# Second attention of a hybrid block: one selected score per column in place of two masked key tiles

## The chip, the cores and the metric

The kernel runs on one core of one Trainium2 chip. The metric is the device time of one execution in microseconds; a kernel's time is the median of its runs. Beside the times stands one profiled execution, read as a page and by views of its trace.

## The reference, cut to what matters

The input is 2 batches of 1024 tokens of 256 values. Four layers follow each other, each with a layer norm in front and added to its input: an attention with one key head, a feed-forward part with 4-bit weights, a second attention, and the same feed-forward part again. The change is in the second attention:

```python
q = rmsnorm(x @ wq.T, q_norm_w)      # 16 heads of 128
k = rmsnorm(x @ wk.T, k_norm_w)      # 4 heads of 128
v = x @ wv.T                         # 4 heads of 128
q, k = rope(q, pos), rope(k, pos)
mask = (q_idx >= k_idx) & (q_idx - k_idx < 128)
scores = where(mask, einsum('bhqd,bhkd->bhqk', q, k_rep) * scale, -inf)
out = einsum('bhqk,bhkd->bhqd', softmax(scores), v_rep) @ wo.T
```

Each group of four query heads shares a key head. A query attends to itself and the 127 tokens before it. With tiles of 128 tokens, query i of a tile sees the keys 0 to i of its own tile and the keys i + 1 to 127 of the tile before: one of the two keys in each of 128 columns.

## The kernel before, in words

Each engine has its own program, written out by hand in order, and semaphores tie them together. The second attention runs over 16 token tiles of 128 tokens, as a loop over 4 chunks of 4 tiles (`CT`, counter `u` in the chunk). While tile t is attended to, tile t + 1 is projected, normalised, roped and transposed, so that its queries and keys are ready when it starts. Keys and values of two neighbouring tiles lie in two slots (`kTb`, `vb`), used in turn.

A tile has four groups of four heads. For a group, TensorE makes scores against both slots (`scores`, L1436), 256 columns a head, in PSUM banks 4 and 5. VectorE (`maxima`, L1068) adds a mask (`window`; `first` in the first tile of a chunk, copied at the loop's head, L1054), scales by the query's root factor, writes the result to `prb` in SBUF and takes its extreme. ScalarE takes the exponentials in place with their sums (`exps`, L657). VectorE takes the reciprocal (`sums`, L1076), GpSimd multiplies (L486). One group later TensorE transposes the probabilities into banks 0 and 1 (`transpose_p`, L1120 with `prb`), four transposes for each key tile; ScalarE copies bank 0 (`prob_half`, L493) and VectorE bank 1 (L1001) to `PT`. Two matmuls with the values follow (`values`, L1399), one for each key tile, and then the output projection (`wo_part`, L1408).

Between the groups TensorE runs the projections of the next tile (`unit`, L1173 to L1175): values, keys and four groups of queries. ScalarE copies each and squares it (`projected`, L622, L624), VectorE sums the squares (`squares`, L960), ropes (`rope_k`, `rope_q`, L970 to L973) and normalises the keys (`norm_k`, L984 to L988). Queries aren't normalised themselves; `norm_q` (L993 to L995) makes their factor, which `maxima` applies. Both use a chain of small linked steps for the reciprocal root (L701 to L706). `token_tile` (L954) normalises the tile after the next one; its transposes go to bank 0 (`tokens`), and `tokens_low` (L1015) makes the low part `xT1l` from there, without which bank 0 isn't free and the next projections can't start.

In the last quarter of a tile TensorE's order is: scores of group 3; probabilities of group 2, whose transposes into bank 0 wait for `xT1l`; output part; keys and first queries transposed (`transpose_qk`, which wait for `norm_k` and the ropes by `qk_final`); values; the other queries transposed. In the second tile of each chunk VectorE also makes the layer norm's moments of four tiles. SP's queue reloads the weights of the last feed-forward part when the last `xT1l` and the last roped queries are there.

## Time and profile before

| | |
|---|---|
| median of 3 runs | 1881.46 us (1879.01 to 1883.78) |
| span of the profiled execution | 1874.4 us, mean granted TensorE clock 0.928 |
| TensorE busy | 1634.9 us, 87% |
| VectorE busy | 1212.4 us, 65% |
| ScalarE busy | 838.7 us, 45% |
| GpSimd busy | 187.3 us, 10% |

The span goes from the first to the last instruction of one profiled execution; the median of the runs is 7.1 us longer. A view by stretches gives the busy time of each engine between two points; the timelines give each instruction with its start, its duration and, in brackets, how long its engine had been idle and what released it. Records of the same line that follow each other are merged (x8).
### The profile page before, as it was taken

The numbers are of one execution on the slowest core, as the hardware profiler recorded it, in microseconds if no ns is written. First come the engines' busy times: TensorE is split into PE (matmuls) and PEld (weight loads), VectorE is DVE, ScalarE is ACT, GpSimd is POOL, SyncE is SP. The second block draws the span as 40 slices with busy tenths as digits, with TensorE's granted clock in tenths as the row PEclk, the third lists the DMA queues.
The fourth block names the chain that finished last, engine by engine and source line by source line (L and its number), as shares of the span: only waits on it lengthen the run. The fifth ranks groups of instructions, "written<-read, shape, count | busy, mean of one in ns | idle before, by whom it ended". The sixth has DMA issues, their size and how long they took to land.

```text
span 1874.4 us, 26009 instructions
## 1 busy us (share of the span) xinstructions
PE 1634.9 (87%) x8130; PEld 1222.6 (65%) x8130; DVE 1212.4 (65%) x2801; ACT 838.7 (45%) x1666; POOL 187.3 (10%) x131
## 2 busy tenths in 40 slices
PE   3349999699998999996888888888888888999998
PEld 3335554655547887884666676766666666887886
DVE  8967664376644444447788788878887877433333
ACT  5423666236662333332545545454455454333332
POOL 3220000000000000002112112112112121000000
PEclk8567999779999999997899999999999999999999
DMA  6440000000003000001000000000000003000000
GB/s 204 148 182 1 1 1 1 2 1 1 1 1 135 1 1 0 0 0 25 1 1 1 1 1 0 1 1 0 1 0 1 1 0 156 24 12 11 0 11 12
DMA packets 19958, 44.29 MB, mean 24 GB/s; under 512 B 7552, under 2 KB 17408, under 8 KB 18304
## 3 DMA queue, kind: packets, MB, share of 16 engines
q1 hardware_dynamic: 19840, 42.96, 6.2%
q8 instruction: 44, 0.72, 0.1%
q14 instruction: 74, 0.61, 0.1%
HBM read 27.23 MB, written 15.73 MB: 23 GB/s over the span
## 4 chain that ended last, share of the span: by engine, by line
PE 58%; DVE 26%; issue 9%; ACT 5%; DVEq 1%; DMA 0%; ACTq 0%; SPq 0%
PE ps L1173 11%; PE ps L1175 11%; PE ps L1174 11%; PE ps L1236 5%; PE ps L1120 4%; PE ps L1252 4%; PE ps L1265 3%; PE ps L1408 3%; DVE rot L971 3%; DVE prb L1068 2%; DVE qk L972 2%; PE ps L1399 2%; ACT prb L657 2%; DVE nmax L852 2%; DVE ssb L984 1%
## 5 line engine op out<-in xcount | busy, mean ns | idle before, releaser
L852 DVE TENSOR_REDUCE nmax<-ps 128x1 f32<-128x512 f32 (+3 forms) x304 | 192.7, 660 | 102.3 <-PE ps L1239 69.6
L922 DVE TENSOR_TENSOR prod<-gel,ps 128x512 f32<-128x512 f32 x128 | 88.0, 688 | 217.4 <-PE ps L1175 215.9
L560 ACT ACTIVATE prob<-ps 128x1024 f32<-128x1024 f32 (+1 forms) x192 | 152.1, 813 | 98.1 <-PE ps L1255 70.0
L486 POOL TENSOR_TENSOR prb<-prb,rcb 128x1024 f32<-128x1024 f32 x64 | 127.9, 1999 | 586.2 <-DVE rcb L1076 586.2
L493 ACT ACTIVATE inh<-prod 128x512 fp32r<-128x512 f32 x128 | 80.9, 632 | 215.3 <-DVE prod L922 215.3
L657 ACT ACTIVATE prb<-prb,nmb 128x256 f32<-128x256 f32 x256 | 127.0, 497 | 95.3 <-DVE nmb L1068 95.3
L1236 PE MATMUL ps<-kTa,qTa 128*128 128x512 f32 (+3 forms) x384 | 160.6, 465 | 9.4 <-DVE nmax L852 5.9
L925 DVE TENSOR_TENSOR inl<-prod,inh 128x512 fp32r<-128x512 f32 x128 | 89.2, 697 | 89.4 <-ACT inh L493 89.4
L1120 PE MATMUL ps<-ident,prb 128*128 128x128 f32 x520 | 81.0, 307 | 75.4 <-DVE xT1l L1015 73.2
L591 ACT ACTIVATE gel<-ps 128x512 f32<-128x512 f32 x128 | 76.4, 597 | 152.5 <-PE ps L1175 152.4
L1408 PE MATMUL ps<-wTb,oT 128*128 128x256 f32 x528 | 143.1, 420 | 0.7 <-ACT oT L493 0.7
L1252 PE MATMUL ps<-qTa,kTa 128*128 128x512 f32 (+3 forms) x384 | 129.5, 412 | 4.6 <-ACT prob L560 4.6
L1399 PE MATMUL ps<-PT,vb 128*128 128x512 f32 x260 | 124.1, 595 | 4.1 <-DVE PT L1001 4.1
L1120 PEld LDWEIGHTS ps<-ident,prb 128*128 128x128 f32 x520 | 69.7, 159 | 87.5 <-issue 80.3
L1436 PE MATMUL ps<-kTb,qTb 128*128 128x256 f32 x512 | 123.0, 384 | 0.0
L1408 PEld LDWEIGHTS ps<-wTb,oT 128*128 128x128 f32 x528 | 108.7, 217 | 16.3 <-ACT oT L493 1.5
L1436 PEld LDWEIGHTS ps<-kTb,qTb 128*128 128x128 f32 x512 | 97.0, 192 | 21.4 <-issue 8.0
L1252 PEld LDWEIGHTS ps<-qTa,kTa 128*128 128x128 f32 x384 | 71.4, 197 | 60.1 <-ACT prob L560 41.1
L1236 PEld LDWEIGHTS ps<-kTa,qTa 128*128 128x128 f32 x384 | 82.7, 219 | 36.6 <-DVE nmax L852 33.0
L1173 PE MATMUL ps<-xTh,wgl 128*128 128x512 f32 x256 | 103.1, 403 | 3.3 <-DVE xTl L898 3.3
L493 ACT ACTIVATE PT<-ps 128x512 f32<-128x512 f32 x65 | 38.9, 598 | 146.5 <-PE ps L1120 146.5
L1174 PE MATMUL ps<-xTl,wuh 128*128 128x512 f32 x256 | 101.6, 397 | 0.0
(203 smaller groups left out, 3683.9 us busy)
## 6 DMA issues: line engine op xcount, KB each, us to landing
wb_keep<-wTs SPq DMA_DIRECT2D x1, 5120.0 KB, 18.7
wTb<-wb_keep SPq DMA_DIRECT2D x1, 5120.0 KB, 17.8
wqr<-L_attn_b_wq SPq DMA_DIRECT2D x1, 2048.0 KB, 11.2
wor<-L_attn_b_wo SPq DMA_DIRECT2D x1, 2048.0 KB, 14.7
X<-L_attn_a_x SPq DMA_DIRECT2D x1, 2048.0 KB, 10.3
wd_keep<-wdl SPq DMA_DIRECT2D x1, 2048.0 KB, 6.3
wd_keep<-wdh SPq DMA_DIRECT2D x1, 2048.0 KB, 10.8
wlow_keep<-wgl SPq DMA_DIRECT2D x1, 2048.0 KB, 15.2
```

The costliest lines, as they stand in the source:

```text
L560: act.activation(prob[:, step % 2, 2 * v:2 * v + 2, 0:w], ps[:, 3 + 2 * v:5 + 2 * v, 0:w], ACT.Exp)\
L657: act.activation(prb[:, g % 2, h, :], prb[:, g % 2, h, :], ACT.Exp, bias=nmb[:, g % 2, h:h + 1], scale=-1.0, accum_out=rsb[:, g % 2, h:h + ...
L852: dve.tensor_reduce(nmax[:, i, half, h0:h0 + nh], ps[:, 1 + n % 2, 0:nh * w].rearrange("p (h k) -> p h k", h=nh), AX.X, ALU.max, negate=Tr ...
L1120: return pe.transpose(o, i, ident[:, :])
L1173: pe.matmul(o, ll, rh, start=start, stop=False)
L1174: pe.matmul(o, lh, rl, start=False, stop=False)
L1175: return pe.matmul(o, lh, rh, start=False, stop=stop)
L1236: last = pe.matmul(bk, qTa[:, q % 2, h, i * P:(i + 1) * P], kTa[:, half * C:half * C + w], start=True, stop=True)
L1252: last = pe.matmul(bk, kTa[:, j * P:(j + 1) * P], qTa[:, q % 2, 2 * v + h, cc * C + w0:(cc + 1) * C], start=True, stop=True)
L1399: last = pe.matmul(ps[:, 6, :], vb[:, kt, g * DB:(g + 1) * DB], PT[:, kt, :], start=kt == 0, stop=kt == 1)
L1408: last = pe.matmul(ps[:, 7, 0:E], oT[:, h, :], woT[:, h, :], start=h == 0, stop=h == HB - 1, skip_group_check=True)
L1436: last = pe.matmul(o.rearrange("p (a k) -> p a k", a=2), qTb[:, 4 * g + h, :], kTb[:, :, g, :], start=True, stop=True)
```

## The change

The scores of the own tile and of the tile before lie in the same PSUM bank. VectorE now copies, where the column is later than the query (`later`), the score of the tile before over that of the own tile, in PSUM; then it takes the maxima of 128 columns a head and multiplies them with the query's factor. ScalarE reads the scores from PSUM and writes 128 columns of probabilities, with the factor as its scale. Normalising and transposing work on 128 columns. `PT[:, 0]` holds all transposed probabilities and `PT[:, 1]` those of the tile before (a product with `earlier`); the values are p_all @ v_now + p_earlier @ (v_before - v_now), the difference made by GpSimd (`vd`). In the first tile of a chunk TensorE adds a mask to the scores of the tile before (`first`: -1e30 where a batch begins, else zero). The root factors of keys and queries are made together (`factors`), the query factor is positive, and the rope tables of the keys take in the root of 128. Scores now wait for the exponentials of the group before (banks 4 and 5), probabilities go to bank 1 alone, and the orders of VectorE and TensorE change. Fewer constants are made at the start.

```diff
-POOL_CONST = 19
+POOL_CONST = 14
+        def keys(a):
+            return ps[:, 4:6, :].rearrange("p b (h a k) -> p a (b h) k", h=2, a=2)[:, a]
...
# gpsimd, in the loop over chunks, tiles u and groups g
+                        v = prb[:, g % 2, :, :]
+                        pool.tensor_tensor(v, v, rcb[:, g % 2, :].rearrange("p (h d) -> p h d", d=1).broadcast_to([P, 4, P]),
+                                           ALU.mult).then_inc(sem("p_final"), 1)
+                        if g == 0:
+                            pool.wait_ge(sem("proj_out"), (c * CT + u) * 6 + 6)
+                            pool.tensor_tensor(vd[:, :], vb[:, 1 - u % 2, :], vb[:, u % 2, :], ALU.subtract).then_inc(sem("v_diff"), 1)
...
# scalar
-                copy(PT[:, 0, :], TP[0], "PT0")
+                copy(PT[:, 0, :], TP[1], "PT0")
...
                     def exps(g):
                         act.wait_ge(sem("nmb"), FROM + t * 4 + g + 1)
+                        act.wait_ge(sem("p_tp"), FROM + t * 4 + g)
                         for h in range(4):
-                            act.activation(prb[:, g % 2, h, :], prb[:, g % 2, h, :],
-                                           ACT.Exp, bias=nmb[:, g % 2, h:h + 1], scale=-1.0,
+                            act.activation(prb[:, g % 2, h, :], keys(u % 2)[:, h, :], ACT.Exp, bias=nmb[:, g % 2, h:h + 1],
+                                           scale=rqk[:, u % 2, 4 * g + h:4 * g + h + 1],
...
# vector
+            def factors(m, par):
+                dve.wait_ge(sem("ss"), m * 5 + 5)
+                ch.link(dve.tensor_scalar(ssb[:, :], ssb[:, :], RMS_EPS * DB, None, ALU.add))
+                rsqrt(rqk[:, par, :], ssb[:, :], rqt[:, :])
...
-            def prob_half(k):
-                dve.wait_ge(sem("p_tp"), FROM + k * 2 + 2)
-                dve.wait_ge(sem("pvb"), FROM + k)
-                dve.tensor_copy(PT[:, 1, :], TP[1]).then_inc(sem("PT1"), 1)
+            def earlier_keys(k):
+                dve.wait_ge(sem("PT0"), k + 1)
+                dve.tensor_tensor(PT[:, 1, :].rearrange("p (h q) -> p h q", h=4), PT[:, 0, :].rearrange("p (h q) -> p h q", h=4),
+                                  earlier[:, :].rearrange("p (a q) -> p a q", a=1).broadcast_to([P, 4, P]), ALU.mult)\
+                   .then_inc(sem("PT1"), 1)
...
-                ch.link(dve.tensor_copy(first[:, :], window[:, 1 - c % 2, :]))
+                dve.tensor_copy(first[:, :], edge[:, 1 - c % 2, :]).then_inc(sem("first"), 1)
...
                     def maxima(g):
-                        dve.wait_ge(sem("expb"), FROM + 4 * (t * 4 + max(0, g - 1)))
-                        dve.wait_ge(sem("p_tp"), FROM + 2 * (t * 4 + g))
                         dve.wait_ge(sem("sb_mm"), t * 4 + g + 1)
                         dve.memset(nmx[:, :], 0.0)
-                        w = window[:, 2, :] if u % 2 else window[:, 0, :] if u else first[:, :]
-                        for h in range(4):
-                            last = dve.tensor_tensor_reduce(
...
+                        now, before = keys(par), keys(1 - par)
+                        sel = later[:, :].bitcast(I32).rearrange("p (a k) -> p a k", a=1).broadcast_to([P, 4, P])
+                        ch.link(dve.copy_predicated(now, sel, before))
+                        ch.link(dve.tensor_reduce(nmx[:, :], now, AX.X, ALU.max, negate=True))
+                        dve.tensor_tensor(nmb[:, g % 2, :], nmx[:, :], rqk[:, par, 4 * g:4 * g + 4], ALU.mult).then_inc(sem("nmb"), 1)
...
                     maxima(0)
-                    prob_half(t * 4)
+                    earlier_keys(t * 4)
+                    token_tile(c * CT + (u + 2), (c * CT + (u + 2)) % TILES, u % 2)
                     sums(0)
-                    token_tile(c * CT + (u + 2), (c * CT + (u + 2)) % TILES, u % 2)
...
                     squares(m, 0)
+                    rope_k(x)
                     maxima(1)
-                    prob_half(t * 4 + 1)
-                    rope_k(x)
+                    earlier_keys(t * 4 + 1)
                     squares(m, 1)
                     sums(1)
                     residual(t, (t + TILES) % (TILES + 1))
-                    norm_k(m)
                     squares(m, 2)
+                    rope_q(x, 0)
                     maxima(2)
-                    prob_half(t * 4 + 2)
+                    earlier_keys(t * 4 + 2)
                     squares(m, 3)
                     sums(2)
-                    rope_q(x, 0)
+                    squares(m, 4)
+                    factors(m, (u + 1) % 2)
+                    norm_k((u + 1) % 2)
                     tokens_low(c * CT + (u + 2), u % 2)
-                    squares(m, 4)
                     maxima(3)
-                    prob_half(t * 4 + 3)
+                    earlier_keys(t * 4 + 3)
                     rope_q(x, 1)
                     sums(3)
-                    norm_q(m, (u + 1) % 2)
...
# tensor
-                pe.wait_ge(sem("qk_final"), m * 3 + (1, 2, 2, 3, 3)[n])
+                pe.wait_ge(sem("qk_final"), m * 3 + (2, 1, 1, 3, 3)[n])
...
+            def transpose_p(k, g):
                 pe.wait_ge(sem("p_final"), FROM + k)
+                for h in range(4):
+                    last = tp(TP[1][:, h * P:(h + 1) * P], prb[:, g % 2, h, :])
+                last.then_inc(sem("p_tp"), 1)
+            def values(k, g, par):
                 pe.wait_ge(sem("oT"), FROM + k)
+                pe.wait_ge(sem("PT0"), k + 1)
+                pe.matmul(ps[:, 6, :], vb[:, par, g * DB:(g + 1) * DB], PT[:, 0, :], start=True, stop=False)
+                pe.wait_ge(sem("PT1"), k + 1)
+                last = pe.matmul(ps[:, 6, :], vd[:, g * DB:(g + 1) * DB], PT[:, 1, :], start=False, stop=True)
...
                     def scores(g):
                         pe.wait_ge(sem("qkT"), t * 5 + g + 2)
-                        pe.wait_ge(sem("nmb"), FROM + k + g)
+                        pe.wait_ge(sem("expb"), FROM + 4 * (k + g))
...
+                            if u == 0:
+                                if g == 0 and h == 0:
+                                    pe.wait_ge(sem("first"), c + 1)
+                                last = pe.matmul(o[:, 1, :], identb[:, :], first[:, :], start=False, stop=True, skip_group_check=True)
...
                     unit(5, 4, nx)
-                    pe.wait_ge(sem("PT0"), k + 3)
+                    pe.wait_ge(sem("qkT"), t * 5 + 5)
                     tokens(c * CT + (u + 2), u % 2)
-                    values(k + 2, 1)
+                    values(k + 2, 1, u % 2)
                     scores(3)
-                    transpose_p(k + 3, 2, [("xT1l", c * CT + (u + 3)), ("PT1", k + 3)])
+                    pe.wait_ge(sem("PT0"), k + 3)
+                    transpose_p(k + 3, 2)
                     wo_part(k + 3, 1)
-                    pe.wait_ge(sem("PT0"), k + 4)
+                    pe.wait_ge(sem("xT1l"), c * CT + (u + 3))
                     transpose_qk(m, 0)
-                    pe.wait_ge(sem("PT1"), k + 4)
+                    pe.wait_ge(sem("PT0"), k + 4)
                     transpose_qk(m, 1)
-                    values(k + 3, 2)
+                    values(k + 3, 2, u % 2)
                     for n in (2, 3, 4):
                         transpose_qk(m, n)
```

## Rows read from the trace of the kernel before

**Rows 1.** The page, part 1: busy us of each engine, share of the span, instructions.

```profile
PE 1634.9 (87%) x8130; PEld 1222.6 (65%) x8130; DVE 1212.4 (65%) x2801; ACT 838.7 (45%) x1666; POOL 187.3 (10%) x131
```

**Rows 2.** Stretches, one per tile: from:to, length, busy us (instructions) by engine, PEclk, DMA.

```profile
1065.40:1107.70 42.30, 37.25 (x171) 28.58 (x171) 33.39 (x85) 22.86 (x58) 7.85 (x4) 0.96 0.00 1
1107.70:1151.50 43.80, 37.59 (x173) 28.64 (x171) 38.74 (x115) 21.35 (x58) 8.14 (x5) 0.96 0.00 0
1151.50:1193.00 41.50, 36.71 (x173) 28.61 (x171) 34.28 (x90) 21.70 (x58) 7.83 (x4) 0.96 0.00 0
1193.00:1236.10 43.10, 38.31 (x173) 29.61 (x172) 35.93 (x98) 21.74 (x58) 8.16 (x5) 0.92 0.00 0
...
sum 688.50, PE 604.16 PEld 465.65 DVE 570.43 ACT 351.54 POOL 127.95; mean PE 37.76 PEld 29.10 DVE 35.65 ACT 21.97 POOL 8.00
```

**Rows 3.** Timeline of TensorE, third tile: start, us, engine, line, operation, count, [idle <-releaser].

```profile
1161.84 1.89 PE L1436 MATMUL ps<-kTb,qTb 128*128 128x256 f32 x8
1163.57 1.04 PE L1120 MATMUL ps<-ident,prb 128*128 128x128 f32 x8
1164.44 1.89 PE L1408 MATMUL ps<-wTb,oT 128*128 128x256 f32 x8
...
1167.55 1.88 PE L1399 MATMUL ps<-PT,vb 128*128 128x512 f32 x4
...
1184.71 1.94 PE L1120 MATMUL ps<-ident,prb 128*128 128x128 f32 x8 [4.49 <-DVE xT1l L1015]
```

**Rows 4.** A stretch behind the gap of rows 3, columns as in rows 2.

```profile
1184.00:1186.00 2.00, 1.29 (x6) 1.32 (x7) 2.00 (x9) 0.17 (x1) 0.00 (x0) 0.51 0.01 4
```

**Rows 5.** Timeline of TensorE, first projections of the second attention.

```profile
872.93 0.47 PE L1173 MATMUL ps<-wqTh,xT1l 128*128 128x512 f32 x1 [2.48 <-ACT sqb L624]
...
873.93 0.63 PE L1173 MATMUL ps<-wqTh,xT1l 128*128 128x512 f32 x1
```

**Rows 6.** Timeline of VectorE, third tile.

```profile
1161.81 0.69 DVE L960 TENSOR_REDUCE ssb<-sqb 128x4 f32<-128x512 f32 x1 [1.39 <-ACT sqb L624]
...
1166.00 0.42 DVE L970 TENSOR_TENSOR rot<-qk,tabs 128x256 f32<-128x256 f32 x1
...
1168.44 0.69 DVE L960 TENSOR_REDUCE ssb<-sqb 128x4 f32<-128x512 f32 x1
...
1174.65 0.48 DVE L1068 CUSTOM_DVE_ANT_0 prb<-ps,window,rq 128x256 f32<-128x256 f32 x1
...
1176.26 0.68 DVE L1001 COPY PT<-ps 128x512 f32<-128x512 f32 x1
...
1179.22 2.38 DVE L971 TENSOR_TENSOR rot<-qk,tabs 128x512 f32<-128x512 f32 x1
...
1181.74 1.22 DVE L972 TENSOR_TENSOR qk<-qk,tabs 128x1024 f32<-128x1024 f32 x1
...
1187.30 0.68 DVE L970 TENSOR_TENSOR rot<-qk,tabs 128x512 f32<-128x512 f32 x1
...
1191.02 0.17 DVE L1076 RECIPROCAL rcb<-rsb 128x4 f32<-128x4 f32 x1
```

**Rows 7.** Timeline of ScalarE, third tile.

```profile
1176.38 0.51 ACT L657 ACTIVATE prb<-prb,nmb 128x256 f32<-128x256 f32 x1 [2.75 <-DVE nmb L1068]
...
1178.36 0.58 ACT L622 ACTIVATE qk<-ps 128x512 f32<-128x512 f32 x1
```

**Rows 8.** Timeline of GpSimd, third tile.

```profile
1178.75 2.31 POOL L486 TENSOR_TENSOR prb<-prb,rcb 128x1024 f32<-128x1024 f32 x1 [7.56 <-DVE rcb L1076]
```

**Rows 9.** Timeline of VectorE, turn of the chunk loop.

```profile
1240.40 0.23 DVE L1054 COPY first<-window 128x256 bf16 x1 [3.36 <-issue]
```

**Rows 10.** Groups by line: operation, shape, count | busy us, mean ns | idle us before.

```profile
L852 DVE TENSOR_REDUCE nmax<-ps 128x4 f32<-128x512 f32 x16 | 11.1, 692 | 22.3 <-PE ps L1239 22.3
...
L704 DVE TENSOR_TENSOR rqt<-rq 128x16 f32<-128x16 f32 x48 | 8.4, 175 | 1.6
...
L560 ACT ACTIVATE prob<-ps 128x256 f32<-128x256 f32 x32 | 11.5, 382 | 9.0 <-PE ps L1255 9.0
```

127 lines of the change are left out of this document (58 added, 69 removed).

## The prediction

> **What bounds the kernel now.** I read the page's busy shares first, then the stretches of the second attention tile by tile, then the timelines of TensorE, VectorE, ScalarE and GpSimd over one tile. TensorE is busy 87% of the span [rows 1], so the question is where it isn't. The second attention takes 688.5 us for 16 token tiles, 172.1 per loop iteration (chunk) of four; one chunk's tiles take 42.3, 43.8, 41.5 and 43.1 us [rows 2]. I work with its third tile, the plainest. There TensorE runs almost without a break except once: 4.49 us in front of the last transposes of the probabilities, which wait for the low token parts `xT1l` (L1015) because both use PSUM bank 0 [rows 3]. After that gap the granted clock is 0.51, the lower of its two levels (1.2 and 2.4 GHz) [rows 4], and eight transposes take 1.94 us, not 1.04 [rows 3]. A tile's mean clock of 0.96 is 3.3 us at the lower level, up to 1.7 us lost; 0.92 is twice that [rows 2]. So 41.5 - 4.5 - 1.7 = 35.3 us is what TensorE needs by itself; VectorE's order sets the rest. In rows 6 the reader is to see that VectorE comes late to the low parts because a rope step took 2.38 us in place of 0.68, and that it stood so while GpSimd normalised the probabilities for 2.31 us [rows 8].
>
> **The change part by part.**
>
> **TensorE.** Four of the eight transposes per group go: eight take 0.87 us start to start [rows 3], so 0.43 a group, 1.7 a tile. The two value matmuls stay two. TensorE alone then needs 33.6 us a tile. The wait for `xT1l` moves behind the last transposes and the output part (0.43 + 1.73 us of work, the latter of the scores' shape, 1161.84 to 1163.57 in rows 3).
>
> **VectorE per group.** Four masked reductions took 1.61 us (1174.65 to 1176.26) [rows 6]. Now there are a selection of 512 columns from PSUM to PSUM, which no row shows, a reduction of 512 (0.69) and a multiply of four columns (0.17, as the small steps) [rows 10]. Nearest to the selection are the 512-column copy out of PSUM, 0.68 us, and an operation of 1024 columns, 1.22 us [rows 6]. It has 512 columns: I take 0.69 and keep 0 below (the whole step cannot cost less than its reduction) and 1.22 above. The step is 0.69 + 0.69 + 0.17 and two links of 0.04 (what the small steps idle): 1.65 us, as before. The earlier tile's probabilities are a product of 512 columns in SBUF (0.69) in place of a copy (0.68). It waits for ScalarE's copy, and everything on VectorE queues behind it; that copy needs 0.43 + 0.6 us and two starts after the scores, about 1.2, and the 1.65 us of maxima cover it; were they shorter, the difference would be a stall.
>
> **VectorE per tile.** One of two reciprocal-root chains goes: twelve links at 0.21 us (8.4 busy and 1.6 idle over 48 [rows 10]), 2.5 us. The normalisation of keys now comes behind all 20 sums, in front of `xT1l`.
>
> **ScalarE.** Four exponentials take 1.98 us a group (1176.38 to 1178.36) [rows 7]. With half the columns, from PSUM, they take at least 4 x 0.38, what 256 columns from PSUM without a sum take [rows 10], and at most 1.98: 1.53 to 1.98, I take 1.75. The Trainium skill, "ScalarE: Activation LUTs", What ACT_TABLE_LOAD costs, says that each operand of one value per partition adds about 93 ns; the scale becomes one, and by that four cost 0.37 us more, some 12 us in all over two groups a tile on the path. No row has both operands.
>
> **Banks.** The scores of the next group now wait for the exponentials, not for the maxima. In the walk below the tightest is the fourth: TensorE arrives at 25.5, the third exponentials end at 25.3. Behind it TensorE has 1.1 us of slack, so I cost it at nothing.
>
> **GpSimd.** Normalising halves (1.0 to 2.0 us; nobody waits). A subtraction of values (`vd`, 512 columns, about 1 us) is added and waits for ScalarE's copy of the values; the next normalising is queued behind it but is due some 7 us later. It is in time for the second group's values at 15 us. SP's reloads for the last stage hang on the last `xT1l` and queries; they move with them, at most 1 us is lost once.
>
> **The lock.** The 2.38 us step and the 2.31 us of GpSimd start and end together [rows 6, 8]; the changed order puts such steps of VectorE behind sums whose normalising is over, so I charge no stall; where one comes it is as long as GpSimd's step, 1 us here. The Trainium skill, "SBUF — State Buffer", Who interferes with whom, says that a VectorE operation with two SBUF inputs and a GpSimd one that reads SBUF exclude each other for a whole instruction. By that the new subtraction may hold up the moments in the second tile of a chunk by up to 1 us, 4 us in all; the rows above agree with it.
>
> **The walk of the third tile**, from its first score. Before, VectorE began the key sums at 10.3 (1161.81 against 1151.5 [rows 2, 6]); with 0.43 less transposing 9.9. Then, with durations of rows 6, 7 and those above: sums 0.69, key rope 2.44 (1166.00 to 1168.44) to 13.0; maxima 1.65; exponentials 1.75; ScalarE's copy and square 1.06 (two of 0.58, 0.1 shared); sums 0.69; query rope 3.72 (1187.30 to 1191.02) to 21.9; maxima 1.65, exponentials 1.75, copy and square 1.06, sums 0.69 to 27.0; root chain 2.5, key normalising 0.69, `xT1l` 0.42 to 30.6; maxima 1.65, product 0.69, query rope 3.72 to 36.7; eight transposes 0.87: 37.6. TensorE came to its gap at 28.7 (1184.71 less 4.49 [rows 3]); less three times 0.43, plus 0.43 and 1.73, it is ready for `xT1l` at 29.5 and waits 1.1, then in pieces for the product and the last rope, together 4 us. VectorE's chain, with ScalarE in it twice, is what is late next; that is why only 0.43 of the 1.7 us of transposing counts.
>
> The fourth tile is the same. The second has the moments (2.3 us longer than the third now [rows 2]), which move into VectorE's 4 us of idling ahead of the key sums: 38.1. In the first, TensorE now waits in its first scores for `first`, a copy at the head of VectorE's loop. VectorE idles 3.36 us at the turn of the loop [rows 9]; from its end at 36.8 the copy is there at 40.4, TensorE at 38.0: 2.4 lost, and 0.3 for extra mask matmuls of 128 columns: 40.3. A chunk: 40.3 + 38.1 + 2 x 37.6 = 153.6. The clock: it fell behind 4.49 us of idling, and behind 2.48 us too, where matmuls of 0.47 us are 0.63 a little later [rows 5]; the new gaps are shorter but close together. Between 0 and 1.7 us a tile I take 0.9, and 1.7 in the first: 158.0. Against 172.1 that is 14.1 a chunk, 56 us. The profiled span is 1874.4, the median of the runs 1881.5; the 7.1 us around the span stay: 1825 us.
>
> **Rivals.** First, VectorE's chain is shorter: exponentials at 1.53 save 0.44 a tile, the clock holds (4.4 a chunk), and neighbouring operations without a link overlap by some 0.08 us each, eight on the chain: 158.0 - 1.8 - 4.4 - 2.6 = 149.2, 92 us off, 1790. For it: TensorE's floor of 33.6 is far below. Second, the clock falls for twice as long in every tile, as in the 0.92 tiles of rows 2: 3.4 each is 167.2, 20 us off, 1861. For it: the gaps, and the stop at `first` right behind the last one. Third, slower: the selection. Three stand on the chain of each tile (the first is hidden), so the forecast's 3.5 us a tile are gone when one takes 0.69 + 3.5 / 3 = 1.86 us; at 2.4, twice the 1024-column row, it adds 5.1 a tile: 82 - 56 = 26 slower, 1907. Against it: every 512-column row of VectorE that no one held up is near 0.69. Fourth, the change doesn't shorten what it names: transposing and GpSimd's time are hidden anyway, only the order counts; that is the forecast already: without the 0.43 a tile it would be 49 of its 56 us, 1832.
>
> **How the numbers follow.** Forecast 0.57, first rival 0.16, second 0.13, third 0.14 (of it 0.05 within 0.3%, 0.09 slower). 0.3%, some 6 us, is about what a measurement of this kernel can tell from no change. Faster is 0.57 + 0.16 + 0.13 = 0.86. Low end: most of the first rival, 1793. High end: selection at 1.22 (+6.4 a chunk over 153.6), the clock at 1.7 a tile (+6.8), 1 for the lock: 167.8, 17 us off, 1865.
>
> **What would show it.** Right: tiles of 38 to 40 us; the 4.49 us gap replaced by pieces under 2 us, the last released by the query rope; rope steps and chain starts without 2 us records; selections near 0.7 us; each chunk's first scores waiting for `first` about 2.4 us. Wrong: a selection well over 1 us, a wait of TensorE for the exponentials or for the products over 1 us, the gap for `xT1l` still at 4 us, or VectorE idle while TensorE runs through.

## The result, and the profile of the changed kernel

The changed kernel takes 1820.8 us (median of four runs) against 1880.2 us, a ratio of 0.967 [0.964, 0.970]; a second series gave 1819.2 against 1878.2, 0.967 [0.965, 0.970]. The forecast was 1825 us. So the time is right. The experiments show that the reason was right in its main part (a chain of VectorE sets a tile) and wrong in its account of where the gain comes from: mostly from the halved work and not from VectorE's order.

Part 1 of the changed kernel's page: VectorE has lost 141 us of busy time, GpSimd 42, TensorE only 28.

```profile
span 1820.4 us, 24815 instructions
PE 1607.0 (88%) x7934; PEld 1178.3 (65%) x7934; DVE 1071.6 (59%) x2260; ACT 820.4 (45%) x1666; POOL 145.5 (8%) x143
```

The four tiles of the second chunk, each from its first scores to the next tile's, with the busy time of each engine and the granted clock (to be read beside [rows 2]):

```profile
core 0: us, PE busy (x) PEld busy (x) DVE busy (x) ACT busy (x) POOL busy (x), PEclk, DMA share, GB/s
1054.38:1093.88 39.50, 36.42 (x172) 26.23 (x171) 25.87 (x58) 22.11 (x59) 5.62 (x6) 0.99 0.00 1
1093.88:1135.12 41.24, 36.82 (x155) 26.73 (x155) 30.49 (x80) 20.45 (x57) 5.46 (x5) 0.96 0.00 1
1135.12:1173.77 38.65, 35.30 (x155) 26.18 (x155) 25.58 (x57) 20.20 (x57) 5.31 (x5) 0.97 0.00 0
1173.77:1211.34 37.57, 34.22 (x157) 25.43 (x155) 25.57 (x57) 20.45 (x58) 5.46 (x6) 1.00 0.00 0
sum 156.96, PE 142.75 PEld 104.58 DVE 107.50 ACT 83.22 POOL 21.84; mean PE 35.69 PEld 26.14 DVE 26.88 ACT 20.81 POOL 5.46
```

A chunk takes 157.0 us. The fourth tile runs at the full clock and is the plainest. TensorE's timeline in it shows three gaps (in brackets: us idle, and who ended it) where [rows 3] had one of 4.49 us:

```profile
1173.77 1.89 PE L1449 MATMUL ps<-kTb,qTb 128*128 128x256 f32 x8
...
1204.56 1.09 PE L1135 MATMUL ps<-ident,qk 128*128 128x128 f32 x8 [1.23 <-DVE xT1l L1031]
...
1208.41 0.66 PE L1135 MATMUL ps<-ident,qk 128*128 128x128 f32 x4 [0.66 <-ACT kTb L512]
1210.41 1.09 PE L1135 MATMUL ps<-ident,qk 128*128 128x128 f32 x8 [1.35 <-DVE qk L993]
1211.34 0.60 PE L1449 MATMUL ps<-kTb,qTb 128*128 128x256 f32 x2
```

VectorE in the same tile, at the points that the prediction's walk named (key sums, selection of the second group, second rope step, fifth sums, key normalising, low token parts, last rope step). The rope step L991, 2.38 us in [rows 6], is 0.68:

```profile
1183.57 0.69 DVE L980 TENSOR_REDUCE ssb<-sqb 128x4 f32<-128x512 f32 x1 [4.13 <-ACT sqb L643]
...
1186.64 0.70 DVE L1084 COPY_PREDICATED ps<-later,ps 128x512 f32<-128x512 int32 x1 [0.15 <-DVE qk L993]
...
1192.37 0.68 DVE L991 TENSOR_TENSOR rot<-qk,tabs 128x512 f32<-128x512 f32 x1
...
1200.13 0.69 DVE L980 TENSOR_REDUCE ssb<-sqb 128x4 f32<-128x512 f32 x1 [0.80 <-ACT sqb L643]
...
1203.40 0.69 DVE L1010 TENSOR_TENSOR qk<-qk,rqk 128x512 f32<-128x512 f32 x1
1204.01 0.42 DVE L1031 TENSOR_TENSOR xT1l<-ps,xT1h 128x256 fp32r<-128x256 f32 x1
...
1209.06 1.22 DVE L993 TENSOR_TENSOR qk<-qk,rot 128x1024 f32<-128x1024 f32 x1
```

What left VectorE is best seen in groups over the whole second attention: busy time and mean ns behind the bar. Before, one group per held step (the tokens' normalising, the key chain's first link, the roots' first shift, a rope step):

```profile
L971 DVE TENSOR_TENSOR rot<-qk,tabs 128x512 f32<-128x512 f32 (+1 forms) x48 | 55.8, 1162 | 0.0
L701 DVE TENSOR_SCALAR rqt<-ssb 128x4 int32<-128x4 int32 (+1 forms) x32 | 33.3, 1039 | 1.1
L954 DVE TENSOR_SCALAR xn<-X,mean,rstd 128x256 f32 x16 | 32.2, 2013 | 1.8 <-issue 0.7
L984 DVE TENSOR_SCALAR ssb<-ssb 128x4 f32<-128x4 f32 x16 | 28.4, 1775 | 0.0
```

Changed, the same rope step and the tokens' normalising, with the selection:

```profile
L1084 DVE COPY_PREDICATED ps<-later,ps 128x512 f32<-128x512 int32 x64 | 44.1, 690 | 59.7 <-issue 58.1 <-DVE qk L993 1.5
L991 DVE TENSOR_TENSOR rot<-qk,tabs 128x512 f32<-128x512 f32 (+1 forms) x48 | 28.6, 596 | 0.0
L974 DVE TENSOR_SCALAR xn<-X,mean,rstd 128x256 f32 x16 | 6.5, 408 | 0.0
```

An operation on four columns took 1.775 us before, and a rope step of 0.6 us on average 1.16. Each tile had four steps that stood still while GpSimd normalised, in the third tile some 6.6 us of VectorE (1.6 each for `xn` and the key link, 1.7 for the step of [rows 6], 1.7 for the shift on 16 columns). All four are gone. The question is which of them were on the path, and whether they went because the order changed or because GpSimd's work was halved.

The times below are medians, and "the stretch" is the second attention from its first scores to the second gate matmul behind it, in the profiled execution: 698.1 us before, 638.8 and 638.6 us in two profiles of the changed kernel.

| kernel | median us | stretch us | tiles of the 2nd chunk us |
|---|---|---|---|
| before | 1878 to 1880 | 698.1 | 42.3, 43.8, 41.5, 43.0 |
| changed | 1819.2 | 638.6 | 39.7, 41.2, 38.6, 37.6 |
| `tp_eight` | 1817.8 | 635.8 | 39.6, 39.5, 38.0, 38.3 |
| `sel_twice` | 1849.1 | 670.0 | 41.5, 42.4, 40.0, 40.9 |
| `before_order` | 1866.8 | 687.8 | 45.2, 44.0, 40.5, 40.1 |
| `two_roots` | 1840.8 | 660.4 | 47.2, 41.2, 37.6, 37.6 |
| `old_order` | 1838.7 | 659.2 | 46.8, 39.2, 38.2, 39.8 |
| `old_order_first` | 1817.0 | 634.8 | 40.0, 39.2, 38.0, 38.3 |
| `first_early` | 1809.8 | 627.3 | 38.0, 39.5, 37.6, 37.6 |
| `moments_split` | 1805.8 | 624.2 | 39.2, 39.0, 37.6, 37.6 |
| `vd_four` | 1809.2 | 624.5 | 39.8, 39.4, 37.6, 37.6 |
| `roots_in_gaps` | 1792.5 | 617.1 | 43.6, 37.6, 35.8, 35.5 |
| `all_three` | 1771.0 | 590.3 | 37.2, 35.7, 36.4, 35.5 |

### The profile page after: what moved, and what is told of

The parts are those of the page before. It is cut to its first block, busy times and chain, and to the rows that moved or that the text cites. A ratio compares the mean times of both kernels' runs of the same rounds, so it can differ in the third digit from the quotient of the medians.

```text
span 1820.4 us, 24815 instructions
## 1 busy us (share of the span) xinstructions
PE 1607.0 (88%) x7934; PEld 1178.3 (65%) x7934; DVE 1071.6 (59%) x2260; ACT 820.4 (45%) x1666; POOL 145.5 (8%) x143
## 4 chain that ended last, share of the span: by engine, by line
PE 57%; DVE 26%; issue 8%; ACT 7%; DVEq 1%; DMA 0%; ACTq 0%; SPq 0%
PE ps L1188 11%; PE ps L1190 11%; PE ps L1189 11%; PE ps L1251 5%; PE ps L1267 4%; PE ps L1280 4%; PE ps L1135 3%; ACT prb L677 3%; DVE qk L992 3%; DVE nmx L1085 2%; DVE ps L1084 2%; DVE nmax L872 2%; DVE rot L990 2%; ACT sqb L643 1%; DVE rot L991 1%
## 5 line engine op out<-in xcount | busy, mean ns | idle before, releaser
L677 ACT ACTIVATE prb<-ps,nmb,rqk 128x128 f32<-128x128 f32 x256 | 113.9, 455 | 131.8 <-DVE nmb L1086 131.8
L1449 PE MATMUL ps<-kTb,qTb 128*128 128x256 f32 x512 | 137.0, 407 | 0.7 <-ACT prb L677 0.7
L1421 PE MATMUL ps<-wTb,oT 128*128 128x256 f32 x528 | 125.0, 380 | 0.7 <-ACT oT L512 0.7
L501 POOL TENSOR_TENSOR prb<-prb,rcb 128x512 f32<-128x512 f32 x64 | 66.7, 1043 | 545.5 <-DVE rcb L1091 545.5
L1251 PEld LDWEIGHTS ps<-kTa,qTa 128*128 128x128 f32 x384 | 85.0, 225 | 36.4 <-DVE nmax L872 32.8
L1135 PE MATMUL ps<-ident,qk 128*128 128x128 f32 x340 | 54.3, 305 | 60.8 <-DVE qk L993 21.6
L1421 PEld LDWEIGHTS ps<-wTb,oT 128*128 128x128 f32 x528 | 95.2, 190 | 11.7 <-ACT oT L512 1.5
L1190 PE MATMUL ps<-xTh,wgh 128*128 128x512 f32 x256 | 102.0, 398 | 0.0
L1189 PE MATMUL ps<-xTl,wgh 128*128 128x512 f32 x256 | 101.6, 397 | 0.0
L1188 PE MATMUL ps<-xTh,wul 128*128 128x512 f32 x256 | 101.5, 396 | 0.0
```

Of the source, the lines that this page charges most:

```text
L677: act.activation(prb[:, g % 2, h, :], keys(u % 2)[:, h, :], ACT.Exp, bias=nmb[:, g % 2, h:h + 1], scale=rqk[:, u % 2, 4 * g + h:4 * g + h ...
L1135: return pe.transpose(o, i, ident[:, :])
L1188: pe.matmul(o, ll, rh, start=start, stop=False)
L1189: pe.matmul(o, lh, rl, start=False, stop=False)
L1190: return pe.matmul(o, lh, rh, start=False, stop=stop)
L1251: last = pe.matmul(bk, qTa[:, q % 2, h, i * P:(i + 1) * P], kTa[:, half * C:half * C + w], start=True, stop=True)
```

## Experiments

**TensorE's share: `tp_eight`.** Changed kernel, each group's transposes twice:

```
-                for h in range(4):
+                for h in (0, 1, 2, 3, 0, 1, 2, 3):
                     last = tp(TP[1][:, h * P:(h + 1) * P], prb[:, g % 2, h, :])
```

> Each group's four transposes of probabilities are issued twice, so TensorE gets back the 0.43 us per group that the change took away. Theory: only the group at the head of a tile, ahead of the key sums, counts, since behind them VectorE's chain is later than TensorE: 0.43 us a tile, about 7 us, 1827 us. The groups' other 1.3 us a tile go into the gaps of TensorE (1.23, 0.66 and 1.35 us in the fourth tile). Rival, TensorE's work sets the tile: 1.7 us a tile, 28 us, 1848 us. That the extra work fills gaps and the clock holds better could give back up to 1 us a tile: not below 1811 us.

1817.8 us, 0.968 [0.966, 0.969] of before: no slower than the changed kernel. The windows of its second and fourth tile:

```profile
1087.01:1126.49 39.48, 36.32 (x172) 27.09 (x171) 30.59 (x80) 20.34 (x58) 5.46 (x6) 1.00 0.00 1
1164.52:1202.83 38.31, 36.18 (x172) 27.54 (x171) 25.63 (x57) 20.87 (x58) 5.61 (x6) 0.99 0.00 0
```

The plain tiles of this kernel, most of them at 38.03 us, are 0.45 longer than the changed kernel's 37.57: one of the four 0.43 counts, as the walk said. The second is 1.8 shorter, because its granted clock is 1.00 and not 0.96. So the extra work partly fills TensorE's gaps (in the plain tiles its wait for `xT1l` is gone), and the higher clock of the second and third tiles pays for the rest. TensorE's 28 us less are worth nothing in this kernel.

**The chain: `sel_twice`.** Changed kernel, each selection issued twice:

```
                         ch.link(dve.copy_predicated(now, sel, before))
+                        dve.memset(nmx[:, :], 0.0)
+                        ch.link(dve.copy_predicated(now, sel, before))
```

> The selection is issued twice per group (the second changes nothing). Theory: a tile is set by the chain of VectorE and ScalarE from the key sums to the last query rope, and three of its four selections (groups 2 to 4) stand on it. One more costs 0.69 + 0.04 us, and about 0.06 for the small memset between the two. Group 2's is partly eaten by the 0.36 us that VectorE idles in front of the third sums, so 1.8 to 2.4 us a tile, 29 to 38 us in all: about 1849 to 1859 us beside 1820 for the changed kernel, and still faster than the kernel before. Rival, TensorE's work sets the tile: under 0.5 us a tile, below 1828 us. Rival, the selection holds other engines too (its operands lie in PSUM banks that TensorE and ScalarE use): above 3 us a tile, over 1868 us.

1849.1 us, 0.985 [0.983, 0.986] of before, 30 us over the changed kernel; the stretch grows by 31.4 us, 2.0 a tile, and the second chunk's third tile is 40.03 us. That is the lower end of the expected range. VectorE's chain sets the tile.

**Order or halved work: `before_order`.** The kernel before, three moves:

```
                     prob_half(t * 4)
-                    sums(0)
                     token_tile(c * CT + (u + 2), (c * CT + (u + 2)) % TILES, u % 2)
+                    sums(0)
...
+                    rope_k(x)
                     maxima(1)
                     prob_half(t * 4 + 1)
-                    rope_k(x)
...
+                    rope_q(x, 0)
                     maxima(2)
                     prob_half(t * 4 + 2)
                     squares(m, 3)
                     sums(2)
-                    rope_q(x, 0)
```

> The kernel before with nothing but three moves on VectorE: tokens normalised ahead of the first reciprocals, key rope ahead of the second maxima, first query rope ahead of the third maxima, as in the changed kernel; still 256 columns, masked reductions, two root chains. Walked as in the prediction with this kernel's own durations (exponentials 1.98, key chain and normalising 3.3 ahead of the third sums): key sums 10.3, second maxima end 15.1, third sums 21.8, query rope 25.5, third maxima 27.1, fifth sums 30.8, low token parts 31.3 instead of 33.1, last rope 37.6. So about 38.5 us a tile instead of 41.5: if the order counts, 30 to 50 us faster than the kernel before, 1830 to 1850 us. If the halved columns count, within 10 us of it.

1866.8 us, 0.993 [0.992, 0.995]: 12 us faster, not 30 to 50, and a little over the 10 of the other expectation. In its third tile (TensorE's wait, then two lines of VectorE) the rope step is no longer held, but the key chain's first link still is (1.66 us, on four columns), the low parts now wait for ScalarE's `xT1h`, and TensorE's values wait for the copy into `PT`:

```profile
1181.62 1.12 PE L1399 MATMUL ps<-PT,vb 128*128 128x512 f32 x2 [2.99 <-DVE PT L1001]
```

```profile
1170.35 1.66 DVE L984 TENSOR_SCALAR ssb<-ssb 128x4 f32<-128x4 f32 x1
1184.33 0.42 DVE L1015 TENSOR_TENSOR xT1l<-ps,xT1h 128x256 fp32r<-128x256 f32 x1 [1.05 <-ACT xT1h L493]
```

My walk for this kernel (last rope at 37.6 us) had neither; it ends at 39.4 (38.18 + 1.22 us from the tile's first scores). By these moves two of the four held steps are free (0.40 us for the tokens' normalising, 0.68 for the rope step), and two stay held (means of 1.65 and 1.80 us for the key link and the shift). Part of what VectorE gains is lost again on TensorE: the copy into `PT` now stands behind the query rope, and the scores of group 3 behind the values that wait for it. This run is not the whole new order with the old work: the key chain stays ahead of the third sums, and TensorE's order and banks are those of before.

**The other way round: `old_order`.** The changed kernel with VectorE's steps in the order of before and two root chains again:

```
+                    sums(0)
                     token_tile(c * CT + (u + 2), (c * CT + (u + 2)) % TILES, u % 2)
-                    sums(0)
...
-                    rope_k(x)
                     maxima(1)
                     earlier_keys(t * 4 + 1)
+                    rope_k(x)
...
+                    key_factors(m, (u + 1) % 2)
+                    norm_k((u + 1) % 2)
                     squares(m, 2)
-                    rope_q(x, 0)
...
                     sums(2)
-                    squares(m, 4)
-                    factors(m, (u + 1) % 2)
-                    norm_k((u + 1) % 2)
+                    rope_q(x, 0)
                     tokens_low(c * CT + (u + 2), u % 2)
+                    squares(m, 4)
...
                     sums(3)
+                    query_factors(m, (u + 1) % 2)
```

> The selected columns stay, VectorE's order is that of the kernel before: tokens normalised behind the first reciprocals, key rope behind the second maxima, the first query rope and the low token parts ahead of the fifth sums, key factors and query factors in two chains of twelve links, the first ahead of the third sums and the second at the end of the tile. Theory (the order carries most of the gain, the halved work little): within 25 us of the kernel before, 1855 to 1885 us; the query rope is held by GpSimd again, but by 1.04 us of normalising instead of 2.3, and the gap in front of the last key transposes comes back. Rival (the halved columns carry the gain): within 12 us of the changed kernel, 1808 to 1832 us.

1838.7 us, 0.979 [0.976, 0.981]: 41 us faster than before, 20 slower than the changed kernel, between the two expectations and below the one I had held. The tiles say why. First and third tile of the second chunk:

```profile
1050.24:1097.08 46.84, 38.41 (x172) 27.43 (x171) 30.57 (x71) 21.82 (x59) 5.87 (x6) 0.93 0.00 1
...
1136.24:1174.48 38.24, 34.41 (x156) 25.73 (x155) 30.55 (x71) 20.89 (x58) 6.02 (x6) 0.99 0.00 0
```

In the third tile VectorE's two held steps are these, the first with GpSimd's normalising beside it. The normalising beside the second is 1.46 us instead of the 2.31 of [rows 8]:

```profile
1153.46 1.04 POOL L501 TENSOR_TENSOR prb<-prb,rcb 128x512 f32<-128x512 f32 x1 [7.55 <-DVE rcb L1098]
...
1153.61 0.92 DVE L1004 TENSOR_SCALAR ssb<-ssb 128x4 f32<-128x4 f32 x1
...
1162.24 1.53 DVE L991 TENSOR_TENSOR rot<-qk,tabs 128x512 f32<-128x512 f32 x1
```

The first held step and its normalising in the third tile of before:

```profile
1169.29 1.90 POOL L486 TENSOR_TENSOR prb<-prb,rcb 128x1024 f32<-128x1024 f32 x1 [9.03 <-DVE rcb L1076]
...
1169.44 1.77 DVE L984 TENSOR_SCALAR ssb<-ssb 128x4 f32<-128x4 f32 x1
```

In both kernels VectorE's step ends within 0.03 us of GpSimd's: at 1171.21 and 1171.19 before, at 1154.53 and 1154.50 here. Half the columns on GpSimd, half the hold. Against the third tile of before, VectorE's order is the same and its last rope ends at 36.94 us of the tile, not 39.60. Of these 2.66 us, 0.85 are the first held step (1.77 to 0.92), 0.85 the second (2.38 to 1.53), 0.5 the earlier key sums (9.79 against 10.31), the other 0.4 the exponentials and small things. The 0.5 is about the 0.43 us of the four transposes that are gone at the tile's head. TensorE's new order has no visible part in the rest: from the key sums to the last rope VectorE waits for TensorE once in either kernel, for the second group's scores (1.29 us before, 1.31 here). The tile is 3.3 us shorter; the last 0.6 lie behind the rope, among TensorE's last transposes, and no run parts its order from its clock there. The loss against the changed kernel lies, in sum, in the first tiles (the other three of the second chunk take 117.2 us, 117.5 there), with one wait of TensorE in each of three chunks:

```profile
1056.24 0.29 PE L1461 MATMUL ps<-first,identb 128*128 128x128 bf16 x1 [5.41 <-DVE first L1078]
```

**`two_roots`.** Only the merging of the root chains undone (`key_factors` and `norm_k` ahead of `squares(m, 2)`, `query_factors` behind `sums(3)`).

> Only the merging of the two reciprocal-root chains is undone: twelve links for the keys and their normalising ahead of the third sums, twelve for the queries at the end of the tile. If a chain taken away is worth its 2.5 us wherever it stood (the term of the sum), this kernel is about 40 us slower than the changed one, 1860 us. By the trace of the changed kernel I expect less: at the tile's end VectorE idles 2.9 us waiting for scores, so the query chain is hidden there; the key chain puts maxima, exponentials and fifth sums 3.0 us later, while the 3.3 us of factors behind the fifth sums are gone: the low token parts come 0.2 us earlier, the last rope at the same time, and TensorE waits some 3 us for the third exponentials instead of for the low parts. So 0 to 1 us a tile, 1815 to 1838 us.

1840.8 us, 0.979 [0.978, 0.981], 21.6 over the changed kernel: 3 us above my upper end, half the sum's 40. Third and fourth tile are 37.6 us, as long as with one chain: on the path the second chain costs nothing there. The loss is again the first tile (47.2 us in three chunks). VectorE at the turn of the loop, from the last link of the query chain:

```profile
1056.50 0.17 DVE L726 SCALAR_TENSOR_TENSOR rqk<-rqt,rqk 128x16 f32<-128x16 f32 x1
1060.24 0.20 DVE L1078 COPY first<-edge 128x128 bf16 x1 [3.57 <-issue]
```

TensorE had begun this chunk's scores at 1054.40 and waited 5.50 us; after it, two score matmuls take 1.17 us instead of 0.65. The query chain was hidden before because nobody waited for VectorE there; the change itself made TensorE wait, by the mask `first`.

**`old_order_first`.** `old_order` with `first` written in the chunk before:

```
+            dve.tensor_copy(first[:, :], edge[:, 1, :]).then_inc(sem("first"), 1)
             with dve.Fori(0, CHUNKS) as c:
-                dve.tensor_copy(first[:, :], edge[:, 1 - c % 2, :]).then_inc(sem("first"), 1)
...
+                    if u == 1:
+                        dve.tensor_copy(first[:, :], edge[:, c % 2, :]).then_inc(sem("first"), 1)
                     residual(t, (t + TILES) % (TILES + 1))
```

> The selected columns with VectorE's old order, and `first` written in the second tile of the chunk before instead of at the head of the loop. In the old order alone three of the four chunks have a first tile of 46.6 to 46.8 us, of which TensorE waits 5.4 us for `first`, which stands behind the queries' root chain and the turn of the loop; the other tiles take 39.2, 38.2 and 39.8 us, in sum what they take in the changed kernel (41.2, 38.7, 37.6). If that wait is all that the old order costs, the first tiles fall to 38.5 to 40.5 us and the kernel to 1812 to 1822 us, level with the changed kernel: then the halved work is the gain, and the order only avoids a wait that the change itself brought in. If the order is worth something in every tile, the kernel stays over 1830 us.

1817.0 us, 0.968 [0.966, 0.969]: level with the changed kernel, and 7 us behind `first_early` below, which has the new order and the same early mask. So VectorE's order, with the merged chain, is worth some 7 us of the 68 between the kernel before and `first_early`. The halved work carries the rest, together with TensorE's new order and banks, which stayed in all of these kernels and were never undone by themselves; by the third tile of `old_order` they are 0.6 of its 3.3 us at most. What the new order saves in held steps (1.6 us in that tile) it loses in good part in waits for ScalarE: in the changed kernel's fourth tile VectorE waits 0.74 us ahead of the second reciprocals, 0.37 ahead of the third sums and 0.80 ahead of the fifth, where the old order has other work at hand and one pause of 1.31 us ahead of the second maxima. The last rope ends at 36.5 us of the tile instead of 36.9.

**What the changed kernel still loses.** The changed kernel again, and three small edits beside it.

> The changed kernel itself, beside the two small edits that follow: 1810 to 1825 us. Its second attention should repeat (tiles of 39.5, 41.2, 38.7, 37.6 us within 0.3 us). The first attention, which the change leaves alone, took some 5 us longer in the profiled execution of the changed kernel than in that of the kernel before, between 400 and 582 us at a granted clock of 0.94 instead of 0.99. If that comes from the code it is there again; if the clock differs from execution to execution, the stretch moves by several us between profiles of the same code.

1819.2 us; the tiles repeat within 0.2 us. The first attention's stretch from 400 to 582 us has a granted clock of 0.97 here, 0.94 in the first profile, 0.98 or 0.99 in those of `tp_eight`, `sel_twice`, `old_order` and `all_three`, whose code is the same up to there. The second attention begins between 891.7 and 898.6 us in the profiles of these kernels. That is the clock from one execution to the next and not the change; it blurs a comparison of two profiled spans by some 7 us.

`vd_four`: GpSimd's subtraction on four columns.

```
-    pool.tensor_tensor(vd[:, :], vb[:, 1 - u % 2, :], vb[:, u % 2, :], ALU.subtract)
+    pool.tensor_tensor(vd[:, 0:4], vb[:, 1 - u % 2, 0:4], vb[:, u % 2, 0:4], ALU.subtract)
```

> GpSimd's subtraction of values covers 4 columns instead of 512 (the output lacks the earlier tile's other differences): its 1.29 us go nearly to nothing. By the reading that it held one step of the moments (1.23 us instead of 0.16), that step falls to 0.16 in each chunk's second tile, which gets 1.0 to 1.1 us shorter: about 4 us in all, and no other tile changes by over 0.2 us. If the long step has another cause, it stays.

1809.2 us, 10 us off where I expected 4. In the changed kernel this step of the moments and GpSimd's subtraction stand side by side in the second tile:

```profile
1103.54 1.23 DVE L724 TENSOR_TENSOR rtmp<-ryy 128x4 f32<-128x4 f32 x1
```

```profile
1103.46 1.29 POOL L506 TENSOR_TENSOR vd<-vb 128x512 f32<-128x512 f32 x1 [1.58 <-ACT vb L512]
```

and in `vd_four` the step is back at its length:

```profile
1097.14 0.17 DVE L724 TENSOR_TENSOR rtmp<-ryy 128x4 f32<-128x4 f32 x1
```

So the hold is shown. The second tiles fall from 41.2 to 38.4 or 39.4 to 39.8 us: 1.1 is the step, and where the clock stays at 1.00 another 1.7 comes back. The third tiles, which the edit doesn't touch and which I expected to move by 0.2 us at most, fall too, from 38.65 to 37.59 in the second chunk: their granted clock is 1.00 instead of 0.97.

`moments_split`: the moments' statistics and means (part 0) stay, their reciprocal root (part 1) moves to the third tile.

```
-                        moments((c + (CHUNKS - 1)) % CHUNKS)
+                        moments((c + (CHUNKS - 1)) % CHUNKS, 0)
+                    if u == 2:
+                        moments((c + (CHUNKS - 1)) % CHUNKS, 1)
```

> The moments of a chunk's second tile are cut in two: statistics and means stay in the second tile, the eleven links of the reciprocal root move to the same place in the third. Theory: the second tile is 2.6 us longer than the third because its moments (5.7 us) end after the key sums could start, 1.07 us of it held by GpSimd's subtraction; VectorE idles 4.1 us at that place in the third. So the second tile falls from 41.2 to between 38.3 and 39.2 us, the third stays: 8 to 12 us in all. Rival, the second tile is long for its clock alone (scores 3.09 us instead of 1.89): it falls by under 0.7 us, under 3 us in all.

1805.8 us, 0.962 [0.961, 0.963]: 13 us off, a little over the range. Second tiles take 37.6 us in two chunks and 39.0 to 39.2 in the other two, where the clock is lower; the third, 38.65 in the changed kernel, is at 37.6 in three chunks although the root has moved there.

`first_early`: the edit of `old_order_first` in the changed kernel.

> `first` is written in the second tile of the chunk before, not at the head of the loop. By the prediction's term this is worth 2.4 us a chunk, 10 us in all. By the trace of the changed kernel TensorE waits 0.82 to 1.0 us for it, and VectorE's own turn of the loop (2 us of idling) lies beside it and is no longer seen by TensorE: 0.8 to 1.3 us a chunk, 3 to 5 us in all, and the wait for the first scores is gone from TensorE's line.

1809.8 us, 9 us off where I expected 3 to 5. The first tile falls from 39.5 to 38.0 in the three chunks that had the wait; the rest is the clock of second and third tiles (1.00 in two of these chunks). The first two windows of its second chunk:

```profile
1050.19:1088.16 37.97, 35.76 (x172) 25.82 (x171) 25.67 (x57) 21.71 (x59) 5.45 (x6) 1.00 0.00 1
1088.16:1127.68 39.52, 35.00 (x156) 25.27 (x155) 30.69 (x81) 20.31 (x58) 5.45 (x6) 1.00 0.00 1
```

The three edits together take the second tile apart: 37.6 us plain, some 0.8 of moments that do not fit, 1.1 held by the subtraction, 1.7 of clock (39.5 against 41.2, the same instructions but for the copy of `first`).

**A faster kernel: `roots_in_gaps` and `all_three`.** The fourth tile of the changed kernel shows where VectorE idles: 4.13 us ahead of the key sums, shorter pauses ahead of the later sums, and some 3 us for the next scores. The merged chain stands where it doesn't idle. So two chains again, the keys' in three pieces (`some(steps, n)` issues its next n links):

```
                     squares(m, 1)
+                    some(steps, 4)
                     sums(1)
                     residual(t, (t + TILES) % (TILES + 1))
+                    some(steps, 1)
                     squares(m, 2)
...
                     squares(m, 3)
+                    some(steps, 7)
                     sums(2)
                     squares(m, 4)
-                    factors(m, (u + 1) % 2)
-                    norm_k((u + 1) % 2)
                     tokens_low(c * CT + (u + 2), u % 2)
+                    norm_k((u + 1) % 2)
...
                     sums(3)
+                    query_factors(m, (u + 1) % 2)
```

> The changed kernel with two root chains again, but placed where VectorE idles: the keys' twelve links in three pieces (4 behind the second sums, 1 ahead of the third, 7 behind the fourth), the queries' twelve at the end of the tile, the key normalising behind the low token parts. If VectorE's chain sets the tile, the low token parts come 2.9 us earlier and the last rope 2.2 us earlier; TensorE's wait for the low parts is gone. 1.8 to 2.4 us a tile, 29 to 38 us: 1782 to 1792 us, though it issues 13 instructions more per tile. If the number of VectorE's instructions counts and not their place, it is slower than the changed kernel by up to 40 us.

1792.5 us, 0.956 [0.954, 0.957], 27 us under the changed kernel, just short of the expected gain; third and fourth tile are 35.8 and 35.5 us, 2.05 less in the fourth. But three first tiles are 43.6 to 44.5 us, with 5.2 to 5.3 us of TensorE's wait for `first`, as in `two_roots`. With the mask early and the moments cut in two as well:

> Root chains in the gaps, moments cut in two and `first` written early, together. If the three act in different places, their gains add: 29 to 38 us, 8 to 12 and 3 to 5, so 1767 to 1782 us. If the second tile's end is set by TensorE once the root chains have moved (its floor is 33.6 us and the gaps are gone), the moments give less: 1775 to 1790 us.

1771.0 us, 0.942 [0.941, 0.944]: 48 us under the changed kernel, 108 under before, inside the first range. Its second chunk:

```profile
1041.83:1079.02 37.19, 35.38 (x172) 25.98 (x171) 28.60 (x70) 21.87 (x59) 5.41 (x6) 1.00 0.00 1
1079.02:1114.70 35.68, 34.20 (x157) 25.52 (x156) 30.62 (x83) 20.57 (x58) 5.47 (x6) 1.00 0.00 0
1114.70:1151.08 36.38, 34.21 (x156) 25.50 (x155) 32.10 (x81) 20.56 (x58) 5.45 (x6) 1.00 0.00 0
1151.08:1186.60 35.52, 34.19 (x156) 25.52 (x155) 28.53 (x70) 20.56 (x58) 5.46 (x6) 1.00 0.00 0
sum 144.77, PE 137.97 PEld 102.53 DVE 119.86 ACT 83.57 POOL 21.78; mean PE 34.49 PEld 25.63 DVE 29.96 ACT 20.89 POOL 5.45
```

VectorE is busy 12 us more per chunk than in the changed kernel, and the chunk is 12 us shorter. The clock is 1.00 throughout. TensorE's busy time is 34.2 of 35.5 us: here the tile is nearly TensorE's own.

## Why the prediction was right, and where it was not

**The walk held.** In the fourth tile the key sums begin at 9.80 us (walked: 9.9), the key rope ends at 12.7 (13.0), the query rope at 21.9 (21.9), the fifth sums at 27.1 (27.0), `xT1l` at 30.7 (30.6), the last rope at 36.5 (36.7), the tile at 37.57 (37.6). Its durations did too: selection 0.69 (64 of them), the step of maxima 1.61 (1.65, though its terms add to 1.63), four exponentials 1.76 (1.75), product 0.68, GpSimd 1.04 and 1.29. `sel_twice` shows that the chain is the path and that one more link costs its length. TensorE's wait for `xT1l` is 1.23 us (1.1).

**ScalarE's second operand.** I had put 0.37 us per four exponentials beside the sum, from the Trainium skill, "ScalarE: Activation LUTs", What ACT_TABLE_LOAD costs. With the figures of that section of the Trainium skill an instruction of 128 columns with two operands of one value per partition is an estimated 479 ns (186 + 0.833 x 128 + 2 x 93); the trace has 455. Nothing came on top of the 1.75 us: four took 1.76. What the second operand costs by itself no run here shows, since the same edit halved the columns and moved the source to PSUM.

**The sum of a chunk was right by luck: two errors of about the same size and opposite sign.** 158.0 us against 157.0. The first tile was forecast at 40.3 + 1.7 and is 39.5: TensorE waits 0.8 to 1.0 us for `first`, not 2.4, because VectorE idles 2.2 us at the turn of the loop and not the 3.36 of [rows 9], and the clock, charged with 1.7, was granted at 0.99. The second was forecast at 38.1 + 0.9 and is 41.2: "which move into VectorE's 4 us of idling" is the step that failed. The moments take 5.7 us there, with the 1.07 us of hold that I had set beside the sum and not in it, and the clock (0.96) costs 1.7 where I took 0.9.

**"I charge no stall" and the rule on the lock.** The Trainium skill, "SBUF — State Buffer", Who interferes with whom, was right where I gave it 4 us by the second tile: 1.23 us instead of 0.17 there, and 0.17 again without the subtraction. The same section of the Trainium skill also counts `tensor_scalar`, where its operands meet some conditions, among the operations that can be held. The trace agrees: the steps of 1.77 and 2.01 us before were of that kind, with one tensor in SBUF. I had looked only for the steps with two. I had also read the 2.38 and the 2.31 us of [rows 6, 8] as starting and ending together; VectorE's step starts 0.47 us after GpSimd's and ends 0.54 after it, so it had to wait for the rest of GpSimd's and then run.

**"Only the order counts", 49 of 56 us: wrong.** This was the fourth rival's reading, which the forecast took over. I wrote of GpSimd "Normalising halves (nobody waits)". Nobody waits for its result, but VectorE waits for it to end, and so halving it shortens a held step of VectorE's from 1.8 to 0.9 us in the old order. With VectorE's old order and the halved work the kernel is as fast as the changed one (`old_order_first`, its mask early) and 7 us behind the new order with the mask early; three moves of the new order with the old work gain 12 us (`before_order`). The walk had the right ends because in the changed kernel's plain tiles no step is held any more; I then credited the order with what the halved work gives in nearly the same measure. The whole new order with the old work, and the halved work with TensorE's old order, were not run.

**"One of two chains goes, 2.5 us"**: true of VectorE's busy time and nearly nothing on the path, since the chain that went had been hidden at the tile's end and the one that stayed moved behind the fifth sums (`two_roots`: 37.6 us tiles with either). Its 21.6 us are the wait for `first`, some 4.5 us longer in three chunks, and the lower clock behind it (0.93 in these tiles); the prediction priced that wait for one position of the copy and not as something that grows with what is queued ahead of it.

**"Only 0.43 of the 1.7 us of transposing counts"**: 0.45 in the plain tile (`tp_eight`), and nothing over the kernel, through the clock. The clock's term, 0.9 us a tile, was 0 in the fourth tile, 1.1 in the third and 1.7 in the second.

**At the end** of the second attention TensorE idles 3.25 us in front of the last feed-forward's gate, 1.64 before. The forecast allowed 1 us for SP's reload. The gate's matmuls wait for the reloaded `wdh`, which SP issues behind the last roped queries:

```profile
1524.41 0.32 SPq L403 DMA_DIRECT2D wdh<-wd_keep  x1
...
1536.77 0.79 PE L1188 MATMUL ps<-xTh,wgl 128*128 128x512 f32 x1 [3.25 <-issue]
```

It lands 11.9 us after its issue, at 1536.3, 0.46 us ahead of the gate and 1.3 us after the gate's other input `xTl` is there (1535.0). In every kernel here with a pause of 3.1 to 3.3 us the reload lands 0.4 to 0.5 us ahead of the gate, in those with 1.6 to 1.7 it lands before `xTl`. So it is the reload, and it costs 1.6 us.

## What to carry to other kernels

Before calling an engine's work hidden, look for other engines' instructions that are many times their usual length while it runs: what counts is not only who waits for its result but who can't run beside it. A step taken from an engine's list is worth something only where it stood on the path; here two chains in the pauses beat one merged chain on the path by 27 us. And a new wait at the head of a loop must be priced with all that may be queued ahead of its releaser, since a cheap place for it can cost 5 us after the next edit.

## What the runs showed of the hardware that I had not expected

- A short wait of TensorE can cost more than its length. Without 0.8 to 0.9 us of waiting in three chunks (`first_early`), or 1.07 us of hold in four (`vd_four`), the medians are 9 and 10 us lower and the stretches 11 and 14 us shorter, as the granted clock of tiles behind went up from 0.96 or 0.97, to 1.00 in most. The extra transposes of `tp_eight` cost nothing, with the same rise of the clock. That the clock rose because of the edit is read from the tiles of one profiled execution each; two of the changed kernel's nine runs lie at 1808 and 1809 us too. Which stall goes with a fall of the clock differs from chunk to chunk (second tiles of `moments_split`: 37.6 in two chunks, 39.0 and 39.2 in the others).
- VectorE's idling at the turn of a loop, with no releaser shown, is not one number: 2.1 to 2.3 us in the changed kernel, 3.4 to 3.6 in `two_roots`.
- A step of four columns waits as long beside GpSimd as one of 512: 0.17 us became 1.77, and 0.68 became 2.38.
- GpSimd is held in turn: a normalising of 512 columns takes 1.46 us beside the rope step in `old_order`, 1.04 elsewhere, as 2.31 and 1.90 before.
